# Turning probabilities and values within 32 partitions on the vector engine, with DMA moves between the blocks

**Profile.** The page is one execution under the profiler, slowest core; times in us unless marked ns, Lnnn a source line. Parts: engine busy times, 40 slices in busy tenths (PEclk is TensorE's granted clock), DMA queues, the critical chain, the costliest instruction groups (busy, mean ns, idle before and its releaser), DMA issues.

```text
span 1224.8 us, 21538 instructions
## 1 busy us (share of the span) xinstructions
PE 1203.9 (98%) x7984; PEld 989.2 (81%) x7984; DVE 755.5 (62%) x1329; ACT 483.6 (39%) x767; POOL 470.0 (38%) x278
## 2 busy tenths in 40 slices
PE   5999999999999999999999999999999999999998
PEld 4788888888888888888888888888888888888877
DVE  7866655565555565667765566555566555776654
ACT  4544434343433444355434434343434343431110
POOL 5553425353333434365443434242535334521000
PEclk9999999999999999999999999999999999999999
DMA  7410101011010101132111101010100101100001
GB/s 249 152 66 7 65 17 68 17 34 51 34 51 34 51 17 51 35 104 70 36 52 35 53 17 68 0 68 17 68 17 34 51 34 51 39 24 18 35 35 52
DMA packets 19354, 60.69 MB, mean 50 GB/s; under 512 B 2544, under 2 KB 2672, under 8 KB 19184
## 3 DMA queue, kind: packets, MB, share of 16 engines
q1 hardware_dynamic: 18080, 57.43, 13.3%
q0 software_dynamic: 768, 2.10, 0.5%
q10 hardware_dynamic: 464, 0.60, 0.1%
HBM read 55.92 MB, written 4.19 MB: 49 GB/s over the span
## 4 chain that ended last, share of the span: by engine, by line
PE 96%; DVE 2%; DMA 0%; issue 0%; ACT 0%; POOL 0%; SPq 0%; DVEq 0%; ACTq 0%
PE proj_ps L1058 17%; PE proj_ps L1060 15%; PE proj_ps L1059 15%; PE y_ps L1058 11%; PE y_ps L1060 11%; PE y_ps L1059 11%; PE soft_ps L1249 6%; PE attn_ps L1317 6%; PE soft_ps L1291 2%; PE soft_ps L1137 1%; PE attn_ps L1074 1%; PE soft_ps L1200 1%; DMA resid<-x_dram 0%; DVE norm L755 0%; DVE x_lo L760 0%
## 5 line engine op out<-in xcount | busy, mean ns | idle before, releaser
L437 POOL TENSOR_TENSOR swapped<-swapped,sin_t 128x512 f32<-128x512 f32 x160 | 236.5, 1478 | 595.7 <-ACT swapped L574 593.9
L1058 PE MATMUL proj_ps<-x_hi,wq_hi 128*128 128x512 f32 x512 | 210.9, 412 | 0.2 <-DVE x_lo L760 0.2
L1058 PE MATMUL y_ps<-wo_hi,o_hi 128*128 128x512 f32 x512 | 202.8, 396 | 0.0
L1060 PE MATMUL proj_ps<-x_hi,wq_lo 128*128 128x512 f32 x512 | 201.2, 393 | 0.0
L1059 PE MATMUL proj_ps<-x_lo,wq_hi 128*128 128x512 f32 x512 | 199.8, 390 | 0.0
L1060 PE MATMUL y_ps<-wo_hi,o_lo 128*128 128x512 f32 x512 | 199.8, 390 | 0.0
L1059 PE MATMUL y_ps<-wo_lo,o_hi 128*128 128x512 f32 x512 | 199.7, 390 | 0.0
L807 DVE SCALAR_TENSOR_TENSOR resid<-y_ps,gate_gain,resid 128x512 f32<-128x512 f32 x128 | 95.7, 748 | 148.3 <-PE y_ps L1060 148.3
L666 ACT CAST o_hi<-attn_ps 128x512 fp32r<-128x512 f32 x128 | 68.7, 589 | 278.8 <-PE attn_ps L1317 278.8
L896 DVE TENSOR_TENSOR soft<-soft_ps,mask_bias 128x512 f32<-128x512 f32 x64 | 44.3, 692 | 162.2 <-PE soft_ps L1249 162.1
L795 DVE TENSOR_TENSOR q_rot<-proj_ps,swapped 128x512 f32<-128x512 f32 x128 | 87.9, 687 | 86.3 <-POOL swapped L437 71.9
(11 more groups left out here) (128 smaller groups left out, 1871.3 us busy)
## 6 DMA issues: line engine op xcount, KB each, us to landing
raw<-wo_dram SPq DMA_DIRECT2D x32, 512.0 KB, 3.5
raw<-wq_dram SPq DMA_DIRECT2D x30, 512.0 KB, 3.2
raw<-wkv_dram SPq DMA_DIRECT2D x15, 512.0 KB, 3.2
raw<-ctx_t_dram SPq DMA_DIRECT2D x8, 512.0 KB, 5.4
out_dram<-q_rot SPq DMA_DIRECT2D x16, 256.0 KB, 2.0
resid<-x_dram SPq DMA_DIRECT2D x4, 512.0 KB, 8.8
resid<-x_dram SPq DMA_DIRECT2D x1, 2048.0 KB, 7.9
raw<-a_t_dram SPq DMA_DIRECT2D x2, 512.0 KB, 3.5
```

The source lines that it names most:

```text
L437: nc.gpsimd.tensor_tensor(swapped[:, u % 2, :], swapped[:, u % 2, :], sin_t[:, g * GROUP:(g + 1) * GROUP], ALU.mult).then_inc(sin_done, 1)
L1058: nc.tensor.matmul(ps, l_hi, r_hi, start=begin and i == 0, stop=False)
L1060: done = nc.tensor.matmul(ps, l_lo, r_hi, start=False, stop=end and i == len(parts) - 1)
```

**Timings so far.**

| what | value |
|---|---|
| time before, median of 2 runs | 1227.36 us (1227.05 to 1227.66) |
| profiled execution | 1226.63 us, span 1224.8 us |
| TensorE busy | 1203.9 us (98%) |
| VectorE busy | 755.5 us (62%) |
| ScalarE, GpSimd busy | 483.6 us, 470.0 us |
| granted clock of TensorE | nine tenths or more in all 40 slices |
| DMA packets | 19354, 60.69 MB |

**Reference program.**

```python
# attention; x is normalised first, keys and values come from ctx
q = (query @ Wq).reshape(nb, q_len, H, D).transpose(0, 2, 1, 3)
k = (key @ Wk).reshape(nb, q_len, KVH, D).transpose(0, 2, 1, 3)
v = (value @ Wv).reshape(nb, q_len, KVH, D).transpose(0, 2, 1, 3)
q = q * cos + _rotate_half(q) * sin
k = k * cos + _rotate_half(k) * sin
scores = jnp.einsum('bhqd,bhkd->bhqk', q, k) / jnp.sqrt(jnp.float32(D))
scores = jnp.where(mask == 0, jnp.float32(-1000000000.0), scores)
attn = jax.nn.softmax(scores, axis=-1)
x = jnp.einsum('bhqk,bhkd->bhqd', attn, v)
return x.transpose(0, 2, 1, 3).reshape(nb, q_len, H * D) @ Wo
...
# the experts: top 16 of 64, rank 8
z = jnp.einsum('bsd,nd->bsn', x, A_w)
z_gated = (z * gate[..., None]).reshape(*z.shape[:-2], BOTTLENECK)
out = jnp.einsum('bsn,on->bso', z_gated, B_w) * SCALING
...
x = x + jnp.tanh(g_xattn[0]) * attention(layernorm(x), ctx_4096, ...)
x = x + jnp.tanh(g_ffn[0]) * experts(layernorm(x), ...)
```

**Modification.** TensorE no longer turns probabilities or values. VectorE turns 32x32 blocks, once for the whole tile into `straight` and once for each of the four blocks on the diagonal, straight to their place. The twelve other blocks of 32 partitions are carried by twelve DMAs within SBUF, from `straight` to `prob_t` or `v_tok`, with rows of 32 elements. SyncE issues them on the queue that carries the weights, at fixed places between the weight loads. ScalarE's copies of the turned probabilities and of the values are gone, and VectorE's copy of the turned values too.

```diff
+BLOCK = 32
+QUADS = P // BLOCK
+MOVED = QUADS * (QUADS - 1) * 16
...
+        turned_v = [straight[:, i, :] for i in range(2)]
...
+        def from_quad(i, q, k):
+
+            return turned_v[i].rearrange("p (t k i) -> p t k i", t=GT, k=QUADS)[q * BLOCK:(q + 1) * BLOCK, :, k, :]
+
+        def prob_block(k, q):
+            return prob_t[:, :].rearrange("p (t q i) -> p t q i", t=GT, q=QUADS)[k * BLOCK:(k + 1) * BLOCK, :, q, :]
+
+        def value_block(g, k, q):
+            return v_tok[k * BLOCK:(k + 1) * BLOCK, g * GT:(g + 1) * GT, q * BLOCK:(q + 1) * BLOCK]
+
+        def own_block(flat_tile, q):
+            return flat_tile.rearrange("p (t k i) -> p t k i", t=GT, k=QUADS)[q * BLOCK:(q + 1) * BLOCK, :, q, :]
+
+        pairs_of_quads = [(q, k) for q in range(QUADS) for k in range(QUADS) if q != k]
...
 # SyncE
+            def move_probs(n):
+                sp.wait_ge(probs_turned, n + 1)
+                sp.wait_ge(attn_done, n)
+                for q, k in pairs_of_quads:
+                    sp.dma_start(prob_block(k, q), from_quad(0, q, k)).then_inc(probs_moved, 16)
+
+            def move_values(it, g):
+                sp.wait_ge(v_turned, it * GROUPS + g + 1)
+                for q, k in pairs_of_quads:
+                    sp.dma_start(value_block(g, k, q), from_quad(1, q, k)).then_inc(v_moved, 16)
+
-            def iteration(it, g_next, restart=False):
+            def iteration(it, g_next, start=False, restart=False):
+                tick0 = it * TICKS
+                if not start:
+                    move_probs(tick0)
                 if restart:
 
                     sp.wait_ge(trig_turned, 2 * HALVES)
                 sp.wait_ge(wq_lo_ready[1], it + 1)
                 load_wq(1, g_next)
+                move_probs(tick0 + 1)
+                move_values(it, 1)
                 sp.wait_ge(wo_lo_ready[0], it + 1)
                 load_wkv(g_next)
                 sp.wait_ge(wo_lo_ready[1], it + 1)
                 load_wq(0, g_next)
+                move_probs(tick0 + 2)
                 sp.wait_ge(wkv_lo_ready, it + 2)
                 load_wo(0, g_next)
+                move_probs(tick0 + 3)
+                move_values(it + 1, 0)
                 sp.wait_ge(wq_lo_ready[0], it + 2)
                 load_wo(1, g_next)
...
 # ScalarE
-                    act.wait_ge(probs_turned, tick0 + (s + 1))
-                    act.wait_ge(attn_done, tick0 + s)
-                    nc.scalar.copy(prob_t[:, :], soft_ps[:, :]).then_inc(probs_copied, 1)
...
-                    if pair == 1 and not last:
-                        lift_values(units[3], owner)
...
 # VectorE
-            def keep_values(it, g):
-                dve.wait_ge(v_turned, it * GROUPS + g + 1)
-                nc.vector.tensor_copy(v_tok[:, g * GT:(g + 1) * GT, :].rearrange("p t d -> p (t d)"),
-                                      soft_ps[:, :]).then_inc(v_copied, 1)
+            def turn_probs(n, first_tick=False):
+                dve.wait_ge(probs_done, n + 1)
+                if not first_tick:
+                    dve.wait_ge(probs_moved, n * MOVED)
+                nc.vector.transpose(turned_v[0], soft_v).then_inc(probs_turned, 1)
+                dve.wait_ge(attn_done, n)
+                for q in range(QUADS):
+                    done = nc.vector.transpose(prob_block(q, q), own_block(soft_v, q))
+                done.then_inc(probs_own, 1)
+
+            def turn_values(name, it, opening=False):
+                u, _, g = place(name, opening)
+                dve.wait_ge(proj_done, it * PROJ + (u + 1))
+                if not opening:
+
+                    dve.wait_ge(v_moved, (it * GROUPS + g) * MOVED)
+                    dve.wait_ge(attn_done, it * TICKS + (g * PAIRS - 2))
+                ps = proj_ps[u % BANKS][:, :]
+                nc.vector.transpose(turned_v[1], ps)
+                for q in range(QUADS):
+                    done = nc.vector.transpose(value_block(g, q, q), own_block(ps, q))
+                done.then_inc(v_turned, 1)
...
-                    if pair == 0:
-                        keep_values(it, g)
+                    turn_probs(tick0 + s, start and s == 0)
...
+                        turn_values(units[3], owner)
...
 # TensorE
-            def turn_values(it, g):
-                u, _, _ = place(f"V{g}")
-                pe.wait_ge(v_lifted, it * GROUPS + g + 1)
-                pe.wait_ge(masked_done, it * TICKS + (g * PAIRS + 1))
-                for t in range(GT):
-                    last = nc.tensor.transpose(soft_ps[:, t * D:(t + 1) * D],
-                                               swapped[:, u % 2, t * P:(t + 1) * P], eye[:, :])
-                last.then_inc(v_turned, 1)
...
-                        pe.wait_ge(probs_copied, n)
+                        pe.wait_ge(masked_done, n)
...
-                    pe.wait_ge(probs_done, n + 1)
-                    if pair == 0:
-                        pe.wait_ge(v_copied, it * GROUPS + g + 1)
-                    for t in range(GT):
-                        done = nc.tensor.transpose(soft_ps[:, t * P:(t + 1) * P], soft_v[:, t * P:(t + 1) * P], eye[:, :])
-                    done.then_inc(probs_turned, 1)
...
-                    pe.wait_ge(probs_copied, n + 1)
+                    pe.wait_ge(probs_own, n + 1)
+                    pe.wait_ge(probs_moved, (n + 1) * MOVED)
+                    pe.wait_ge(v_moved, (it * GROUPS + g + 1) * MOVED)
```

More of the change, by code:

```diff
@@ L182, in flamingo_block @@
         rope_done = sem("rope_done")
-        v_lifted = sem("v_lifted")
         v_turned = sem("v_turned")
-        v_copied = sem("v_copied")
+        v_moved = sem("v_moved")
         scores_done = sem("scores_done")
@@ L194, in flamingo_block @@
         probs_turned = sem("probs_turned")
-        probs_copied = sem("probs_copied")
+        probs_own = sem("probs_own")
+        probs_moved = sem("probs_moved")
         even_done = sem("even_done")
@@ L379, in _ @@
                 load_mask(part)
+            move_values(0, 0)
+            move_probs(0)
             sp.wait_ge(bias_ready, HALVES * GROUPS)
@@ L386, in _ @@
             for half in range(HALVES):
-                iteration(half * KVH, 1, restart=half == 1)
+                iteration(half * KVH, 1, start=half == 0, restart=half == 1)
                 with sp.Fori(1, LAST) as g:
@@ L559, in staging_free @@
                 name, back = before(u, 2, opening)
-                _, r, g = place(name, opening and not back)
+                if name[0] == "V":
+                    name, back = before(u, 4, opening)
                 if opening and back:
                     return
[L563 to L566, removed]
+                act.wait_ge(rope_done, (it - back) * ROT + place(name, opening and not back)[1] + 1)
             def swap(name, it, opening=False):
@@ L574, in swap @@
                 nc.scalar.copy(swapped[D // 2:D, u % 2, :], ps[0:D // 2, :]).then_inc(swap_done, 1)
[L576 to L580, removed]
             def copy_route(k):
@@ L690, in _ @@
             fill_tables(0, 1)
-            lift_values("V0", 0, opening=True)
             for half in range(HALVES):
@@ L855, in gate_bottleneck @@
                 dve.wait_ge(z_done, i + 1)
+                if i == 0:
+                    dve.wait_ge(probs_moved, NIT * TICKS * MOVED)
+                if i == 1:
+                    dve.wait_ge(v_moved, NIT * GROUPS * MOVED)
                 if i >= 2:
@@ L998, in _ @@
             normalise(1, 1)
+            dve.wait_ge(wq_lo_ready[1], 1)
+            turn_values("V0", 0, opening=True)
             make_bias(1)
@@ L1094, in bank_free @@
                 if r is None:
-                    pe.wait_ge(v_lifted, (it - back) * GROUPS + g + 1)
+                    pe.wait_ge(v_turned, (it - back) * GROUPS + g + 1)
                 else:
@@ L1183, in bottleneck @@
                 if i == 0:
-                    pe.wait_ge(v_lifted, NIT * GROUPS)
+                    pe.wait_ge(v_turned, NIT * GROUPS)
                     pe.wait_ge(rope_done, NIT * ROT)
@@ L1260, in iteration @@
                         turn_tile(1, 1, None)
-                    if pair == 0:
-                        turn_values(it, g)
                     if last:
@@ L1344, in _ @@
             project_output(NIT - 1, 1, 2, [0, 1], True)
-            pe.wait_ge(probs_copied, end)
+            pe.wait_ge(masked_done, end)
             turn_bottleneck(0)
```

**Effect.** The kernel now needs 6.0% more time.

The changed kernel takes 1301.59 us (median of two runs, 1300.34 to 1302.85) against 1227.36 us before: ratio 1.0605, 95% interval 1.0559 to 1.065. It is 74 us slower.

What follows compares the result with a forecast made beforehand. TensorE was taken to bound the kernel: removing 96 turns at 0.45 us saves 43 us, giving 1184 us; some 12 us for weight-load waits, tighter ticks and the ends led to 1197 us, range 1182 to 1330 us.

Steps and rivals of the forecast that it cites:

- TensorE's gain: On TensorE: 96 turns of probabilities and values removed at 0.45 us each, 43 us, giving 1184 us if nothing else ended last.
- the sum that was to fit between the end of the softmax and the attention matmuls: Each tick, softmax to attention: one vector transpose, twelve SyncE issues and the last landing, 6.5 us, fitting in 8.9 us.
- the term for the issue: SyncE's twelve issues in each train, one after the other: 0.33 us each.
- the bad case: SyncE's issues at 0.5 us each, which short rows may cost: 8.5 us in all, still just fitting.
- The room: From probabilities ready at 775.38 to TensorE reaching the attention matmuls at 784.3, without this tick's turns: 8.9 us.
- The other terms: Between softmax and attention matmuls: one 128x512 vector transpose at 0.69 us and the last load's landing at 1.8 us.
- The other side: Twelve-DMA trains at 1 us each overrun the room by 5.6 us in 64 ticks: about 1540 us; slower by over 2%: 0.34.
- The weight loads behind the trains: On SyncE's queue, weight loads behind moves make ScalarE wait in some ticks; some 12 us, including tighter ticks and the ends.
- VectorE's work: On VectorE between softmax and attention matmuls: one transpose of 128x512, estimated at 0.69 us.

**Why the prediction was wrong.**

The prediction was 1197 us, faster than the 1227.4 us of the kernel before; the kernel takes 1301.6 us and is 74 us slower.

- **The main cause is the serial issue of twelve DMAs in every train.** SyncE needs 0.60 us for one, 0.64 us from start to start, 7.7 us for a train. Without the moves the kernel took 1216.7 us, so they cost 84.9 of the 1301.6 us. With all twelve issued but a quarter of the rows it still took 1282.1 us; with six full moves in a train 1224.5 us; with the probabilities' trains shared by SyncE (eight moves) and ScalarE (four), and two weight loads put ahead of the values' moves, 1238.2 us.
- **TensorE's gain was nearly right.** The prediction took 0.45 us for each of 96 turns, 43 us. With the moves and most of VectorE's turns left out the kernel took 1190.8 us, 36.6 us under the kernel before. An ordinary tick, from one start of the attention matmuls to the next, is 16.02 us there, against 16.52 and 16.98 in turn before. The 48 ticks of the middle iterations gave 35.0 us of the gain; the start, the meeting of the halves and the end together gave next to nothing.
- **The step that failed is the sum that was to fit between the end of the softmax and the attention matmuls, and in it the term for the issue.** It was taken as 0.33 us, from a load of 512 KB, with 0.5 us as the bad case. It is 0.64 us, and the sum (VectorE's turn, twelve issues, the landing) is 0.84 + 7.7 + 1.5 = 10.0 us in place of 6.5, or of 8.5. The room was 8.9 us. By this sum a train at 0.5 us would just have fitted; at 0.64 us it sets the tick, 17.1 us in place of the 16.0 of TensorE alone. One small term, taken twelve times in a row and 64 times over, made the kernel slower. The other terms were near: 0.7 us for the turn, 1.8 for the landing.
- **The other side was named with the right mechanism.** A train that outlasts its room was the rival, at 1 us an issue and about 1540 us; slower by over 2% had a chance of 0.34. The price was between the two and so is the time.
- **The weight loads behind the trains were seen and priced too low.** In the prediction 12 us were added for them, the tight ticks and the ends together. With two loads ahead of the values' moves in all but the last iteration of each half, the kernel took 1281.7 us: the order alone cost 19.9 us. A load that comes late makes ScalarE wait, then VectorE, then TensorE. In two of ten such ticks matmuls ran at half pace behind TensorE's wait (granted clock 0.81 in the 9 us measured, after a wait of 1.82 us), and these two took 20.1 us where the eight others took 18.1 to 18.5.
- **VectorE's work was left out of the sum,** but for one turn of 0.7 us. VectorE was busy for 62% of the kernel before, and the 162 us more that it got were given no price. Leaving four of its five turns out of the kernel without moves gave 26.0 us back (1216.7 to 1190.8 us). By the attention starts, 14.9 us of that are in 52 ordinary ticks (16.3 against 16.02 us), and 11.1 us at the start and where the halves meet, where VectorE has no idle time. This omission alone would have missed the forecast of over 2%: with no move issued at all the kernel is 0.9% faster than before.

Together: 1227.4 - 36.6 (TensorE's turns, net of VectorE's one that was left) + 26.0 (VectorE's other turns) + 84.9 (the moves) gives the 1301.6 us. These are differences of runs, each with more left out than the one before it; taken in another order, the shares would differ. Of the 84.9 us, the order of the loads accounts for 19.9 and the sharing of the issues for 43.6. The last 21.4 us, between the kernel with two queues (1238.2 us) and the one without moves, were not taken apart by a run; 4.7 of them lie ahead of the first attention and 7.9 where the halves meet, by the attention starts of the two traces. That the slow normalisation described below adds to VectorE's part was not tested.

The Trainium skill, "DMA: Bandwidth & Descriptors", section "Rules for kernel authors", says that spreading DMAs over several issuing engines does not raise bandwidth and only saves time of the issuing sequencer. The traces agree with the second part: with packets and bytes the same (79.66 and 79.67 MB), the saved issue time was worth 43.6 us here. The first part no run here tests, as the DMA engines are idle for three quarters of the time. The same page, section "Anatomy of one DMA — SWDGE (gpsimd) path", puts the fixed cost of a DMA that GpSimd issues near 2.0 us and most of it in the completion. These moves are issued by SyncE, and this case shows 1.5 us from the end of a train's last issue to the start of the matmuls, and 7.7 us of issues ahead of it.

**What to carry to other kernels.**

A DMA's issue is a term of its own, paid one after the other on its queue: count the issues between producer and consumer, and take the price from DMAs of the same kind, not from a large plain load; if only such a row exists, work out at what price the train stops fitting and at what price the sign turns, and set the chances by them. Here the train stops fitting at 0.53 us an issue ((8.9 - 0.7 - 1.8) / 12). By the same estimate the forecast of 1197 us reaches the 1227 us of before at 0.57 us, since 64 trains of 12 issues add 7.7 us for each 0.01 us. Both are less than twice the 0.33 us of the one row at hand. Then ask what else waits in the same queue behind the train, and whether the engine that takes over the work has idle time in the tightest stretch, not on the average.

**What the runs showed of the hardware that was not expected.**

- A move of 128 rows of 128 bytes within SBUF took SyncE 601 ns to issue, one of 32 rows 590 ns, and a 512 KB load from HBM 333 ns. Neither the bytes nor the number of rows explains the difference; what does was not tested.
- ScalarE's issues (622 ns) ran beside SyncE's (601 ns) without slowing them, and ScalarE's own copy ran during its issue (the copy at 793.10 us beside the issue at 792.60).
- VectorE turns 128x512 in 712 ns, but a diagonal block of 32x128 takes 292 ns in the mean, so four of them, a quarter of the elements, take 1.21 us.
- In the kernel without moves two normalisations of 128x512 took 6.11 us together where the median is 540 ns each, at the time of GpSimd's splitting of the context (4.75 us for two, from 562.12 us). The kernel before has its slowest at 2.59 us. That the two engines hinder each other there is a guess from the overlap; the DMA engines moved 210 GB/s in the 5 us from 565 us, and no run parts the two.
